# The resampler's steps in pairs, with its matmuls ordered by tile shape

### What does this kernel compute?

```python
x = layer_norm(x, ln1_w, ln1_b)
lat = layer_norm(latents, ln2_w, ln2_b)
lat = lat * (1.0 + scale[:, None, :]) + shift[:, None, :]
q = jnp.einsum('bld,ed->ble', lat, Wq)
kv_in = jnp.concatenate((x, lat), axis=-2)
kv = jnp.einsum('bld,ed->ble', kv_in, Wkv)
k, v = jnp.split(kv, 2, axis=-1)
...
logits = jnp.einsum('bhqd,bhkd->bhqk', q * attn_scale, k * attn_scale)
w = jax.nn.softmax(logits.astype(jnp.float32), axis=-1).astype(logits.dtype)
out = jnp.einsum('bhqk,bhkd->bhqd', w, v)
out = out.transpose(0, 2, 1, 3).reshape(b, n2, INNER)
return jnp.einsum('ble,de->bld', out, Wo)
```

### What was edited?

Two steps are taken together. TensorE first does the 64-row work of both (shift, maximum, score), then side work and products in turn. Keys, queries, projections and values are computed in halves of 64 columns of the stationary operand, as the products and sums already are. The shift reads 64 rows per head instead of one, of which all but one hold zeros. VectorE and GpSimd fold the two halves of the sum, so that the sum's matmul runs over one tile instead of two. Adding the projection moves from step 4 to step 6 of VectorE's list, scaling from step 2 to step 4.

```diff
-        SUMS = NSTEP - 1
+        SUMS = NSTEP
...
-                        mm = pe.matmul(psum[:, bank, 0:cut[y + 1] - cut[y]], wkT[:, p * P:(p + 1) * P], cT[:, b % 2, cut[y]:cut[y + 1]],
-                                       start=True, stop=True)
+                        for hh in range(2):
+                            mm = pe.matmul(psum[EA * hh:EA * (hh + 1), bank, 0:cut[y + 1] - cut[y]],
+                                           wkT[:, p * P + EA * hh:p * P + EA * (hh + 1)], cT[:, b % 2, cut[y]:cut[y + 1]], start=True, stop=True)
...
-                        for t in range(2):
-                            for hh in range(2):
-                                mm = pe.matmul(psum[EA * hh:EA * (hh + 1), bank, 0:S], ones_f[:, :], psumm[:, x % 2, hh, t, :],
-                                               start=(t == 0), stop=(t == 1))
+                        for hh in range(2):
+                            mm = pe.matmul(psum[EA * hh:EA * (hh + 1), bank, 0:S], ones_f[:, :], psumm[:, x % 2, hh, 0, :],
+                                           start=True, stop=True)
...
-                            mm = pe.matmul(psum[0:rows, bank, (t % 2) * S:(t % 2 + 1) * S], cT[:, b % 2, k:k + rows],
-                                           wv[:, quad * 2 * P:(quad + 1) * 2 * P], start=True, stop=True)
+                            for at in range(0, rows, EA):
+                                to = min(at + EA, rows)
+                                mm = pe.matmul(psum[at:to, bank, (t % 2) * S:(t % 2 + 1) * S], cT[:, b % 2, k + at:k + to],
+                                               wv[:, quad * 2 * P:(quad + 1) * 2 * P], start=True, stop=True)
...
-                        pe.matmul(psum[0:n, slot + hh, 0:len(own) * S].rearrange("p (t n) -> p t n", n=S), ones_b[EA * hh:EA * hh + 1, 0:n],
-                                  srow[EA * hh:EA * hh + 1, u % 2, :].unsqueeze(1).to_broadcast([1, len(own), S]), start=True, stop=False)
+                        rows = slice(EA * hh, EA * (hh + 1))
+                        pe.matmul(psum[0:n, slot + hh, 0:len(own) * S].rearrange("p (t n) -> p t n", n=S), ones_b[rows, 0:n],
+                                  srow[rows, u % 2, :].unsqueeze(1).to_broadcast([EA, len(own), S]), start=True, stop=False)
...
-                    for s in range(NSTEP):
+                    for s in range(0, NSTEP, 2):
                         g = NSTEP * u + s
                         shift(u, s)
                         for w, i in max_at[g]:
                             max_group(w, i)
-                        for m in aux_at.get((u, s, BEFORE), ()):
+                        score(u, s)
+                        shift(u, s + 1)
+                        for m in aux_at.get((u, s, ROWS_AT), ()):
                             aux(m)
-                        score(u, s)
-                        for n in aux_at.get((u, s, AFTER), ()):
+                        score(u, s + 1)
+                        for w, i in max_at[g + 1]:
+                            max_group(w, i)
+                        for n in aux_at.get((u, s, VALUES), ()):
                             aux(n)
-                        if g >= 1:
+                        if g >= 2:
+                            product(*divmod(g - 2, NSTEP))
+                        for n in aux_at.get((u, s, KEYS), ()):
+                            aux(n)
+                        if g >= 2:
                             product(*divmod(g - 1, NSTEP))
                         for n in aux_at.get((u, s, LATE), ()):
                             aux(n)
```

More of the change, by code:

```diff
@@ L200, in build_program @@
     summed1 = sem("summed1")
+    rows_cleared = sem("rows_cleared")
     with nc.Block() as block:
@@ L378, in resampler @@
         ones_f = sb(st, "ones_f", [P, EA])
-        ones_b = sb(st, "ones_b", [EA + 1, P], BF16)
+        ones_b = sb(st, "ones_b", [P, P], BF16)
         lnc = sb(st, "lnc", [P, 2])
@@ L411, in _ @@
                 def _(pool):
+                    pool.memset(ones_b[:, :], 0.0).then_inc(rows_cleared, 1)
                     pool.memset(mbs[:, 1, :], 0.0).then_inc(bias_rows_made, 1)
@@ L419, in _ @@
                     dve.memset(ones_f[:, :], 1.0)
-                    dve.memset(ones_b[:, :], 1.0)
+                    dve.wait_ge(rows_cleared, 1)
+                    for hh in range(2):
+                        dve.memset(ones_b[EA * hh:EA * hh + 1, :], 1.0)
                     dve.tensor_scalar(scl[:, :], condT[:, :], 1.0, vecs[:, 0:1], ALU.add, ALU.mult).then_inc(mod_step, 1)
@@ L462, in resampler @@
         nm = sb(st, "nm", [P, 2, QT, EA + 1], BF16)
-        srow = sb(st, "srow", [EA + 1, 2, S], BF16)
+        srow = sb(st, "srow", [P, 2, S], BF16)
         yraw = sb(st, "yraw", [P, 2, S])
@@ L488, in resampler @@
         NFIRST = len(tasks)
-        BEFORE, AFTER, LATE = range(3)
+        VALUES, KEYS, LATE, ROWS_AT = range(4)
         for u in range(UNITS):
             b, p = divmod(u, PAIRS)
-            for s in range(NSTEP):
+            for s in range(0, NSTEP, 2):
                 if s == 6 and u + 1 < UNITS:
[L494 to L498, removed]
+                    place_aux((u, s, ROWS_AT), ("rows", u + 1, 0))
+                if u // 2 + 1 < UNITS // 2:
+                    place_aux((u, s, VALUES), ("v", u // 2 + 1, 4 * (u % 2) + s // 2))
+                if u + 2 < UNITS:
+                    place_aux((u, s, KEYS), ("k", u + 2, s // 2))
                 if s == 0 and u % 2 == 0 and u + 2 < UNITS:
@@ L568, in aux @@
                             b, p = divmod(2 * x + j, PAIRS)
-                            mm = pe.matmul(psum[:, bank, j * S:(j + 1) * S], wqT[:, p * P:(p + 1) * P], xnT[:, b * S:(b + 1) * S],
-                                           start=True, stop=True)
+                            for hh in range(2):
+                                mm = pe.matmul(psum[EA * hh:EA * (hh + 1), bank, j * S:(j + 1) * S],
+                                               wqT[:, p * P + EA * hh:p * P + EA * (hh + 1)], xnT[:, b * S:(b + 1) * S], start=True, stop=True)
                     elif kind == "k":
@@ L591, in aux @@
                         for q in range(QT):
-                            mm = pe.matmul(psum[:, bank, q * D:(q + 1) * D], yn[:, q * P:(q + 1) * P], wo[:, x % PAIRS, :],
-                                           start=True, stop=True)
+                            for hh in range(2):
+                                mm = pe.matmul(psum[EA * hh:EA * (hh + 1), bank, q * D:(q + 1) * D],
+                                               yn[:, q * P + EA * hh:q * P + EA * (hh + 1)], wo[:, x % PAIRS, :], start=True, stop=True)
                     else:
@@ L672, in _ @@
                             aux(n)
+                product(UNITS - 1, NSTEP - 2)
                 product(UNITS - 1, NSTEP - 1)
@@ L698, in aux @@
                     elif kind == "rows":
-                        act.activation(srow[:, x % 2, :], psum[0:EA + 1, bank, 0:S], ACT.Copy).then_inc(aux_read, 1)
+                        if x == 0:
+                            act.wait_ge(rows_cleared, 1)
+                        act.activation(srow[0:EA + 1, x % 2, :], psum[0:EA + 1, bank, 0:S], ACT.Copy).then_inc(aux_read, 1)
                     elif kind == "sum":
@@ L715, in _, with exponentials @@
                     aux(n)
+                def exponentials(u, s):
+                    g = NSTEP * u + s
+                    slot, n, own = 2 * (g % 2), KTS[2 * s][1], tiles_of(s)
+                    act.wait_ge(scored, g + 1)
+                    if g >= NP:
+                        was_u, was_s = divmod(g - NP, NSTEP)
+                        act.wait_ge(pv_done, g - NP + 1)
+                        act.wait_ge(summed, SUMS * was_u + max(was_s, 1))
+                        act.wait_ge(summed1, SUMS * was_u + max(was_s, 1))
+                    act.activation(probs[0:n, g % NP, :, 0:len(own), :],
+                                   psum[0:n, slot:slot + 2, 0:len(own) * S].rearrange("p h (t n) -> p h t n", n=S),
+                                   ACT.Exp, scale=EA ** -0.5).then_inc(exp_done, 1)
                 for u in range(UNITS):
[L717 to L720, removed]
+                    for s in range(0, NSTEP, 2):
+                        exponentials(u, s)
+                        for m in aux_at.get((u, s, ROWS_AT), ()):
                             aux(m)
[L722 to L731, removed]
+                        exponentials(u, s + 1)
+                        for n in aux_at.get((u, s, VALUES), ()):
+                            aux(n)
+                        for n in aux_at.get((u, s, KEYS), ()):
                             aux(n)
@@ L809, in add_probs @@
                         dve.tensor_tensor(to, to, probs[0:n, g % NP, 1, 0:len(own), :], ALU.add).then_inc(summed1, 1)
+                    if s == NSTEP - 1:
+                        dve.wait_ge(summed1, SUMS * u + s)
```

(17 more changed lines are left out.)

### Where does the old version spend its time?

The page is one execution under the profiler, slowest core; times in us unless marked ns, Lnnn a source line. Parts: engine busy times, 40 slices in busy tenths (PEclk is TensorE's granted clock), DMA queues, the critical chain, the costliest instruction groups (busy, mean ns, idle before and its releaser), DMA issues. The chain is left out here.

```text
span 4857.9 us, 85460 instructions
## 1 busy us (share of the span) xinstructions
PE 3796.8 (78%) x32892; PEld 1748.5 (36%) x32892; DVE 3040.3 (63%) x6228; ACT 2598.5 (53%) x3527; POOL 707.0 (15%) x702
## 2 busy tenths in 40 slices
PE   5999999966865886768866787668867688658879
PEld 3555555533623223322333223322233223332236
DVE  4555555554256993579745995569935796559931
ACT  3555555525253773547743675537735576427733
POOL 2333232230013001210013000130013000130000
PEclk9999999977977997879977898779979899779979
DMA  1000000012124221232124120142123221242201
GB/s 51 4 10 4 10 4 1 1 40 74 32 62 115 50 43 52 66 89 45 29 72 115 36 48 24 57 122 49 37 63 85 64 45 32 62 115 43 50 20 31
DMA packets 238809, 236.96 MB, mean 49 GB/s; under 512 B 23438, under 2 KB 209482, under 8 KB 237258
## 3 DMA queue, kind: packets, MB, share of 16 engines
q1 hardware_dynamic: 238410, 231.48, 18.7%
HBM read 137.55 MB, written 93.43 MB: 48 GB/s over the span
## 5 line engine op out<-in xcount | busy, mean ns | idle before, releaser
L1220 ACT ACTIVATE probs<-psum 128x1024 f32<-128x1024 f32 x1472 | 1468.6, 1024 | 535.5 <-PE psum L1156 525.0
L1235 DVE TENSOR_REDUCE mp<-psum 128x1 f32<-128x400 f32 (+1 forms) x3072 | 1602.4, 569 | 179.9 <-PE psum L1126 152.5
L1126 PE MATMUL psum<-kst,qst 57*128 57x400 bf16 (+1 forms) x3072 | 546.8, 351 | 374.5 <-DVE mp L1235 298.3
L1169 PE MATMUL psum<-probs,v_ctx 128*9 128x256 f32 (+1 forms) x9984 | 759.6, 383 | 1.5 <-ACT probs L1220 1.5
L1156 PE MATMUL psum<-qst,kst 57*128 57x256 bf16 (+1 forms) x5888 | 599.3, 283 | 58.2 <-ACT probs L1220 46.5
L771 DVE TENSOR_REDUCE mp<-psum 128x2 f32<-128x928 f32 (+1 forms) x256 | 287.5, 1123 | 290.8 <-PE psum L608 290.7
L310 POOL TENSOR_SCALAR rstd<-mv 128x2 f32<-128x2 f32 x84 | 18.8, 224 | 2914.2 <-DVE mv L336 2913.7
L728 ACT ACTIVATE probs<-psum 128x1024 f32<-128x1024 f32 (+1 forms) x256 | 248.3, 970 | 350.0 <-PE psum L633 348.6
L1156 PEld LDWEIGHTS psum<-qst,kst 57*128 57x128 bf16 (+1 forms) x5888 | 181.4, 97 | 660.8 <-issue 414.9
L1204 ACT ACTIVATE qst<-psum 1x512 bf16<-1x512 f32 x416 | 241.3, 580 | 294.8 <-PE psum L1142 289.8
L1248 DVE TENSOR_REDUCE nm<-psum 128x2 bf16<-128x512 f32 x448 | 290.1, 693 | 163.1 <-PE psum L1133 160.8
(11 more groups left out here) (195 smaller groups left out, 4667.1 us busy)
## 6 DMA issues: line engine op xcount, KB each, us to landing
kst<-k_ctx_parts SPq DMA_DIRECT2D x192, 350.2 KB
qst<-q_parts SPq DMA_DIRECT2D x416, 56.0 KB
k_ctx_parts<-hi_layers SPq DMA_DIRECT2D x72, 300.0 KB, 4.0
k_ctx_parts<-mid_layers SPq DMA_DIRECT2D x72, 200.0 KB, 3.5
kst<-k_self_parts SPq DMA_DIRECT2D x192, 56.0 KB
q_parts<-hi_layers SPq DMA_DIRECT2D x24, 384.0 KB, 2.6
l_moe_w<-in_L_w SPq DMA_DIRECT2D x32, 256.0 KB, 2.7
W<-in_layers SPq DMA_DIRECT2D x7, 1155.0 KB
```

The costliest lines, as they stand in the source:

```text
L1126: mm = pe.matmul(psum[:, bank(n + hh), 0:cut[c + 1] - cut[c]], qst[rows, r, j, qt * P:(qt + 1) * P], kst[rows, r, j, cut[c]:cut[c + 1]], s ...
L1169: mm = pe.matmul(psum[VW * c:VW * c + VC, AB, 0:S], v[0:n, b, t, 4 * quad + c, :], probs[0:n, m % NP, (2 * hh + j) * S:(2 * hh + j + 1) * ...
L1220: act.activation(probs[0:n, s % NP, :], psum[0:n, slot(("step", s)):slot(("step", s)) + 2, :].rearrange("p a n -> p (a n)"), ACT.Exp, scal ...
L1235: dve.tensor_reduce(mp[:, u % 2, 2 * j + qt, hh, c:c + 1], psum[:, bank(n + hh), 0:cut[c + 1] - cut[c]], op=ALU.max, axis=AX.X).then_inc(m ...
```

### How fast was the old version?

| | |
|---|---|
| median of three runs | 4891.28 us |
| profiled execution, its own time | 4859.74 us |
| its span | 4857.9 us |
| granted TensorE clock, mean over the span | 0.897 |
| PE, PEld, DVE, ACT, POOL busy, of the span | 78%, 36%, 63%, 53%, 15% |
| 400 to 500 us (resampler): PE, PEld, DVE, ACT, POOL busy | 99.38, 52.60, 57.76, 52.47, 33.45 us |
| granted clock in 400 to 500 us | 1.00 |

### What happened to the run time?

Run time went down by 1.5%.

The changed kernel takes 4818.91 us (median of 4 runs, 4816.63 to 4824.81) beside 4892.2 us for the kernel before (4 runs): a ratio of 0.985, 95% interval 0.9835 to 0.9866. It is faster by 1.5%, 73 us.

The account below looks back on a forecast made before the run. TensorE was taken to bound the resampler. A gain of about 2.9 us a unit, 94 us over 32 units, less 20 us of new waits, took 4891 to near 4815 us, 8 times in 10 between 4760 and 4865 us.

Parts of the forecast that it names:

- The resampler is bound by TensorE: Resampler, 400 to 500 us: TensorE busy 99.4 of 100 us without idle time, so start-to-start distance of matmul groups counts.
- A gain of 0.37 us a step: Each resampler step: shift, side work, score and product together save 0.37 us, 3.0 us for a unit's eight steps.
- the two changes of shape left in each pair: Pairs of steps on TensorE: the shape changes still left give back 0.5 us of the gain.
- The shift (0.10 us): Shift before the maximum: from 0.32 to about 0.22 us, like the maximum's two 64-row matmuls, 0.10 us saved.
- the keys (0.15 us): Keys in 64-column halves beside products: from 0.98 to about 0.83 us, 0.15 us saved, if halves run side by side.
- The score and the product: Score and product groups in each step: about 0.06 us saved each where their neighbour's shape now stays the same.
- the sum where 0.45 us were put: Sum matmul over one tile instead of two: saves 0.45 us a unit.
- The halves run side by side: Side work in 64-column halves: both halves run at once, as the two heads of the product do.
- The way to a slower kernel: Halves run one after the other, doubling K and V: +3.5 us a unit, some 5000 us; chance of slower 0.05.
- A new wait of the late tasks: Late tasks behind K on the shared bank wait about 0.4 us; with other short waits 0.6 us a unit, 20 us.
- ScalarE and VectorE have slack: ScalarE and VectorE in the resampler: claimed to have slack; no size given.

### Why was the prediction right in its time, and which of its terms were off?

The predicted time was 4815 us, and the kernel takes 4819 us, against 4892 us before. The mechanism was right; two terms of the sum were mis-sized in opposite directions, so that the closeness of the number is partly luck.

The main cause is the tile shape of neighbouring matmul groups. TensorE sets the end of the resampler, and a group starts later behind a neighbour of another shape than behind one of its own. With the pairs kept and all old shapes put back, the kernel took 1.0018 of the time before, so nothing was gained; with the steps one by one and the new shapes it took 0.9872, against 0.985 for the whole change. A unit, one batch and one pair of heads in 8 steps, took 29.69 us before, and there are 32. The whole change gains 2.15 us a unit; the 64-row shift is worth 1.40 us of the paired kernel's time and the 64-column halves 1.09 us, while pairs on the old shapes cost 0.34 us, though the shorter sum is in them. The plainest sign is a group that the change leaves as it was: the same eight score matmuls reach the next group after 0.95 or 0.96 us when a foreign shape stands next, and after 0.86 us among their own. The granted clock is no rival: it was 1.00 from 300 to 900 us in all six kernels.

The side work in halves is itself another instruction form, so part of its gain could lie in the halves and not in the neighbours. Two kinds of groups that stand ahead of a shift from one row, a foreign shape either way, tell them apart. With all old shapes a projection there takes 0.65 us (621.43 to 622.08 us) and a query 1.06 us; with the one-row shift but the side work in halves, a projection takes 0.59 us (631.91 to 632.50 us) and a query 1.02 us:

```profile
621.43 0.71 PE L596 MATMUL psum<-wo,yn 128*128 128x128 f32 x4
622.08 0.39 PE L628 MATMUL psum<-srow,ones_b 1*128 1x512 bf16 x2
```
```profile
631.91 0.66 PE L599 MATMUL psum<-wo,yn 128*64 128x128 f32 x8 [0.24 <-ACT kb L715]
632.50 0.39 PE L633 MATMUL psum<-srow,ones_b 1*128 1x512 bf16 x2
```

So some 0.05 us come from the halves themselves, and of the 0.15 us that the keys gain beside products most comes from the neighbours, as far as these two kinds tell.

The Trainium skill, "TensorEngine Tiling (Array Packing)", section "Tiling Modes", says that changing the tiling mode, and not just the tile, drains TensorE. This case's traces agree in direction and give the size: with the next group of the same shape a score takes 0.86 us and with another shape 0.95 us, a product 0.87 and 0.97 to 1.02 us.

Two steps, one with values and one with keys, a late sum among them, took 7.90 us before, from the first one's shift to the shift behind the second:

```profile
601.45 0.39 PE L624 MATMUL psum<-srow,ones_b 1*128 1x512 bf16 x2
...
609.35 0.39 PE L624 MATMUL psum<-srow,ones_b 1*128 1x512 bf16 x2
```

After, two such steps take 7.13 us (619.90 to 627.03 us in its trace). Point by point:

- The resampler is bound by TensorE: right. Its busy share fell from 99.4 to 94.9 us of 100 us while the kernel became faster. Busy time counts overlapped groups to their modelled ends, and the new order has real waits; so the distance from start to start is the measure, not the share.
- A gain of 0.37 us a step where neighbours share a shape, less 0.5 us a unit for the two changes of shape left in each pair: the mechanism held, but both terms were put too low. The two steps just shown gain 0.77 us; without the shorter sum (0.97 to 0.59 us) and with the wait of 0.40 us put aside, that is 0.39 us a step with the two changes left in it, where the prediction's terms make 0.31 us (3.0 less 0.5 us, over eight steps). The shift (0.10 us) and the keys (0.15 us) came as said. The score and the product were put at 0.06 us each, and gained 0.10 us (0.96 to 0.86 us) and some 0.15 us (1.01 or 1.02 to 0.87 us). The two changes left cost more than was allowed for them, some 0.19 us a pair or 0.8 us a unit: the maximum takes 0.29 us before values and 0.20 us before a score, the product 0.97 us before a shift and 0.87 us before its own shape. All in all the gross gain was, by estimate, 3.5 us a unit (eight times 0.39 us, 0.38 us for the sum where 0.45 us were put, 0.05 us for the projection), not 2.9 us.
- The halves run side by side: right. Keys in halves take 0.83 us to the next group, not twice 0.98 us. The way to a slower kernel, halves one after the other, did not occur.
- A new wait of the late tasks (sum, query, projection), which stand close behind the keys on the one shared bank: foreseen, but sized at 0.6 us a unit where the gross gain less the net 2.15 us leaves about 1.4 us. One late sum or projection loses 0.40 us as said, but the two together already lose 0.8 us in each unit. Queries wait too (0.67 us of idle time each, as only half a product stands ahead of them), and values wait for the copy of the row maxima in each unit. TensorE's waits for copies sum to 25.2 us of idle time between 300 and 900 us, about 22 units, where the list of waits of the kernel before has none for a copy. Making the second copy of the keys from the first one in SBUF, so that the bank is free one copy earlier, gave back 0.78 us a unit.
- ScalarE and VectorE have slack: right on average, not at each place. With the bank free earlier the next wait was VectorE's reduction (8.4 us of idle time between 300 and 900 us in place of 1.2 us).

The two wrong sizes are 0.6 us and 0.8 us a unit with opposite signs, some 20 to 25 us each over 32 units, and they nearly cancel: the prediction's net was 2.3 us a unit, the measured one 2.15 us. What the prediction did not separate is what the pairs are worth: with the new shapes, 0.15 us a unit, 5 us, which the timed ratios cannot tell from nothing. In pairs there are fewer changes of shape, but the keys and the late task come close together on one bank; in single steps the bank has time, but one maximum in each unit waits for VectorE.

### What carries over to other kernels?

Where TensorE is the bound, list its groups in order with their tile shape and read the distance from start to start: some 0.1 to 0.15 us were lost here at each change of shape. The whole change took 70 us of 4892 us, about 12 us of it by the shorter sum and the rest on the same streamed columns. First bring stray groups to the shape of their neighbours (zero rows for a one-row matmul, halves of columns), which needs no new order and brought nearly all of the gain here; reorder only then, and count the uses of each shared bank, since work that comes closer together on TensorE meets the copies that empty it.

### What did the runs show of the hardware?

A matmul over 64 rows of which all but one are zero is no slower than one over a single row: among 64-row groups it takes 0.22 us to the next group in place of 0.31 us, and the score ahead of it, itself unchanged, 0.86 us in place of 0.96 us.

VectorE's scaling of a unit, a product of two SBUF operands, took 424 ns in every unit before and 1520 ns in the median after, with no change to the operation but its place in VectorE's list. Source view of it in before, then in after, and what ran beside it in after:

```profile
L787 DVE TENSOR_TENSOR yn<-yraw,rec x32: 424/424/426, 125.9 to 1028.7; 128x256 f32<-128x256 f32 x32
```
```profile
L814 DVE TENSOR_TENSOR yn<-yraw,rec x32: 425/1520/1532, 127.0 to 958.9; 128x256 f32<-128x256 f32 x32
```
```profile
603.18 1.53 DVE L814 TENSOR_TENSOR yn<-yraw,rec 128x256 f32<-128x256 f32 x1
```
```profile
601.74 2.70 POOL L912 TENSOR_TENSOR psumm<-psumm,probs 128x512 f32<-128x512 f32 x2 [3.59 <-ACT probs L746]
```

GpSimd now has two additions to make one after the other, from 601.74 to 604.44 us, and the scaling that began at 603.18 us ends at 604.71 us, 0.27 us behind them. The Trainium skill, "SBUF — State Buffer", section "SBUF: two separate sides", says that a VectorE instruction with two SBUF inputs and a GpSimd instruction that reads SBUF share a port pair as a lock, and that the later one is held up entirely. The traces agree in this, as the scaling ends only behind GpSimd's additions. With the steps one by one and the scaling again in its old place, GpSimd's addition begins behind it (601.43 and 601.15 us in that trace), and all 32 scalings take 424 to 426 ns:

```profile
L799 DVE TENSOR_TENSOR yn<-yraw,rec x32: 424/425/426, 122.3 to 964.7; 128x256 f32<-128x256 f32 x32
```
